# A two-layer graph attention kernel: two late loads in used tiles, late stages placed anew, the last chunk turned before it is scaled

**Trace summary.** One profiled execution on the slowest core, in us unless ns is written; L12 is line 12 of the kernel. 1 busy time (PEld: TensorE's weight loads), 2 busy tenths in 40 slices (PEclk: granted clock), 3 DMA queues, 4 the chain that ended last, 5 costly groups with the idle time before them and its releaser, 6 DMA issues.

```text
span 861.1 us, 22049 instructions; the slowest of 8 cores (853.0 to 861.1 us)
## 1 busy us (share of the span) xinstructions
PE 650.0 (75%) x9602; PEld 632.6 (73%) x9602; DVE 682.9 (79%) x933; ACT 721.2 (84%) x851; POOL 99.4 (12%) x158
## 2 busy tenths in 40 slices
PE   1488887785988589694977688985877768676893
PEld 0378787775988589694977678885877768676883
DVE  3689879959897789768987698967889697969676
ACT  0499999779787979689998999869987999588853
POOL 4321000100001000100101000010001000100110
PEclk9979999998999799988998889987989969888997
DMA  9999999999999999999999999999999999995800
GB/s 147 84 86 87 85 87 85 87 86 79 81 86 87 87 86 87 86 87 86 86 87 86 85 86 88 86 86 86 87 87 83 87 88 86 87 86 53 69 9 15
DMA packets 19252, 71.03 MB, mean 82 GB/s; under 512 B 2128, under 2 KB 2512, under 8 KB 19024
## 3 DMA queue, kind: packets, MB, share of 16 engines
q0 software_dynamic: 18432, 67.12, 93.4%
q1 hardware_dynamic: 576, 2.36, 1.0%
q10 hardware_dynamic: 144, 0.10, 0.1%
HBM read 270.63 MB, written 0.26 MB: 315 GB/s over the span
## 4 chain that ended last, share of the span: by engine, by line
ACT 36%; DVE 21%; PE 17%; DMA 13%; issue 10%; POOL 2%; ACTq 0%; DVEq 0%; SPq 0%
ACT a L545 23%; PE acc L795 12%; DMA ring<-adj 11%; DVE a L1071 5%; ACT late L580 5%; DVE a L1063 4%; ACT kept L563 3%; DVE entries L1053 2%; DMA xs<-x 2%; DVE R L1121 2%; POOL stats L429 2%; PE acc L842 1%; ACT kept L591 1%; PE S L757 1%; PE S L744 1%
## 5 line engine op out<-in xcount | busy, mean ns | idle before, releaser
L795 PE MATMUL acc<-G,a 128*128 128x130 f16 x7904 | 539.0, 230 | 104.7 <-DVE a L1071 99.4
L795 PEld LDWEIGHTS acc<-G,a 128*128 128x128 fp8e4 x7904 | 516.9, 103 | 114.2 <-DVE a L1071 101.2
L545 ACT ACTIVATE a<-srow,bigd 128x1024 uint8<-128x1024 f32 x448 | 475.3, 1142 | 26.6 <-PE acc L795 26.6
L1063 DVE TENSOR_TENSOR a<-ring,a 128x1024 uint32<-128x1024 uint32 x98 | 119.7, 1222 | 94.8 <-ACT a L545 85.2
L424 POOL DMA_DIRECT2D ring<-adj x107 | 57.3, 535 | 618.6 <-DVE a L1071 610.6
L1053 DVE TENSOR_TENSOR entries<-entries,ring 128x1024 uint32<-128x1024 uint32 x99 | 120.7, 1219 | 0.0
L1071 DVE TENSOR_TENSOR a<-ring,a 128x1024 uint32<-128x1024 uint32 x98 | 119.4, 1219 | 0.0
L817 PE MATMUL S<-late 128*128 128x130 f16 x384 | 51.1, 222 | 19.2 <-issue 19.2
L580 ACT ACTIVATE late<-srow,bigd 128x1024 uint8<-128x1024 f32 x56 | 59.5, 1138 | 0.0
L817 PEld LDWEIGHTS S<-late 128*128 128x128 fp8e4 x384 | 38.2, 100 | 20.3 <-issue 20.3
L817 PE MATMUL S<-late,kept 128*128 128x130 f16 x384 | 51.4, 224 | 0.0
(11 more groups left out here) (163 smaller groups left out, 608.5 us busy)
## 6 DMA issues: line engine op xcount, KB each, us to landing
ring<-adj POOLq DMA_DIRECT2D x107, 512.0 KB, 22.8
kept<-adj POOLq DMA_DIRECT2D x16, 512.0 KB, 59.2
late<-adj POOLq DMA_DIRECT2D x5, 512.0 KB, 94.2
xs<-x SPq DMA_DIRECT2D x1, 1792.0 KB, 15.2
xs<-x SPq DMA_DIRECT2D x1, 256.0 KB, 3.4
out<-ex SPq DMA_DIRECT2D x2, 128.0 KB, 1.8
wp<-weights ACTq DMA_DIRECT2D x1, 98.0 KB, 3.5
```

The lines of the kernel that those rows point to most:

```text
L545: r = nc.scalar.activation(to[:, b], srow_of(0, g)[:, 0:rows], ACT.Relu, bias=bigd[0][:, blocks * l + b:blocks * l + b + 1], scale=BIG)
L795: r = nc.tensor.matmul(chunk(g, k), tile[:, n, b * P:(b + 1) * P].bitcast(FP8), G0[:, near_blocks * l + n, c].rearrange("p t e -> p (t e)" ...
L1063: tts(u32(to), u32(tile), u32(to), ALU.bitwise_and).then_inc(a1_ready, 1)
```

**Starting point.**

| what | value |
|---|---|
| median of 3 runs | 865.5 us (864.68 to 867.33) |
| profiled execution: its time; span of its slowest core | 864.14 us; 861.1 us |
| spans of the 8 cores | 853.0 to 861.1 us |
| busy: PE, DVE, ACT, POOL | 650.0, 682.9, 721.2, 99.4 us |
| adjacency tiles read | 67.12 MB, DMA 93.4% of the span |
| 765:785, rate of DMA | 82 to 90 GB/s |
| 785:790, 790:795, 795:800, rate of DMA | 50, 6, 3 GB/s |
| 785:825, busy: PE, DVE, ACT | 27.9, 31.4, 31.7 of 40 us |
| pass over the `or` at 781.82 us (VectorE) | 2.1 us |

**Task.**

```python
def layer(h, adj, W, a1, a2):                 # the second layer uses W.T
    Wh = h @ W                                # 8192 x 64
    e = leaky_relu((Wh @ a1)[:, None] + (Wh @ a2)[None, :], 0.2)
    attention = softmax(where(adj > 0, e, -9e15), axis=1)     # 8192 x 8192
    return elu(attention @ Wh)

for W, a in (L0, L1):
    h = relu((x - mean(x)) / sqrt(var(x) + 1e-5))             # over 64 features
    x = x + layer(h, adj, W, a)
```

**Modification.** Loads 122 and 123 go into kept tiles 10 and 11 instead of the ring, so that the ring serves later loads sooner; the output of the checks goes to kept tile 2. The tables of the late stages, compares, masks, checks and units are changed: five units of group 6 instead of three stand among the jobs. For the last chunk TensorE turns the centred rows (not yet divided by the deviation), relu is taken of them, and the division is applied to Wh as it is copied. This works because relu commutes with a positive factor. Its share of the sum over all nodes then comes from a matmul of ones with the scaled Wh. The pass over the `or` (`odd_entries`) goes from slot 120 to the place ahead of the last group's sums, `far_entries` behind `mean_rows`, and `decide` ahead of the second half of the store.

```diff
-SIXTH = (4, 5, 6, 6, 8, 8, 10, 11, 11, 12, 13, 14, 16, 17, 18, 18, 20)
-CLOSE = (4, 4, 4, 4, 6, 6, 7, 8, 8, 8, 8, 9, 11, 11, 12, 12, 13)
-EIGHTH = (4, 4, 4, 4, 6, 6, 7, 9, 9, 9, 9, 10, 12, 12, 12, 12, 13)
+SIXTH = (5, 6, 6, 6, 7, 9, 9, 12, 12, 12, 13, 14, 15, 15, 17, 18, 19)
+CLOSE = (4, 4, 4, 4, 6, 7, 8, 9, 9, 9, 9, 10, 11, 12, 13, 13, 15)
+EIGHTH = (4, 4, 4, 5, 6, 6, 8, 9, 10, 10, 11, 12, 13, 13, 16, 17, 17)
...
-COMPARES = tuple((16 * q + 16 + a, 0) for q in range(6) for a in (9, 11)) + ((119, 1), (120, 1), (124, 1))
-MASKS = tuple((16 * q + 16 + a, 2) for q in range(6) for a in (10, 12)) + ((120, 1), (121, 1), (128, 1))
+COMPARES = tuple((16 * q + 16 + a, 0) for q in range(6) for a in (9, 11)) + ((118, 2), (120, 0), (124, 2))
+MASKS = tuple((16 * q + 16 + a, 2) for q in range(6) for a in (10, 12)) + ((120, 2), (121, 1), (127, 2))
-UNITS_LATE = {124: 2, 125: 3, 126: 4}
-CHECKS = ((120, 2), (121, 0), (121, 2), (122, 2), (123, 2), (124, 2), (126, 1), (128, 2))
+UNITS_LATE = {121: 2, 122: 3, 125: 4, 126: 5, 127: 6}
+CHECKS = ((119, 1), (121, 0), (122, 0), (122, 2), (123, 1), (125, 2), (126, 1), (129, 2))
-AHEAD_AT = (61, 63, 66, 77, 79, 92, 94, 108, 110)
+AHEAD_AT = (61, 62, 63, 73, 76, 91, 93, 108, 112)
...
+    LAST_CHUNK = MB + NG - 1
-        checked = kept[:, 11]
+        checked = kept[:, 2]
+        SPARE_PLACES = {122: 10, 123: 11}
...
+            if n in SPARE_PLACES:
+                return kept[:, SPARE_PLACES[n]]
+            return early[:, n - KEPT] if n < KEPT + EARLY else ring[:, ring_turn(n) % AHEAD]
+        def ring_turn(n):
+            return n - KEPT - EARLY - sum(spare < n for spare in SPARE_PLACES)
+        def had_place(n):
+            return max(s for s in range(n) if s not in SPARE_PLACES and s >= KEPT + EARLY and ring_turn(s) == ring_turn(n) - AHEAD)
...
-                if n >= KEPT + EARLY + AHEAD:
-                    pool.wait_ge(a2_ready, n - AHEAD + 1)
-                    if n - AHEAD >= CHECKED:
-                        pool.wait_ge(entries_checked, n - AHEAD - CHECKED + 1)
+                if n in SPARE_PLACES:
+                    pool.wait_ge(unitsL, NB * (SPARE_PLACES[n] // 2 + 1))
+                elif n >= KEPT + EARLY + AHEAD:
+                    before = had_place(n)
+                    pool.wait_ge(a2_ready, before + 1)
+                    if before >= CHECKED:
+                        pool.wait_ge(entries_checked, before - CHECKED + 1)
...
+                if m == LAST_CHUNK:                                    # copy_wh
+                    act.wait_ge(rstd_ready, m + 1)
+                    for n in range(blocks):
+                        r = nc.scalar.activation(whc[:, n, 1:F + 3], S[1][:, n * EW:(n + 1) * EW], ACT.Copy,
+                                                 scale=stats[:, 4, n:n + 1])
+                    r.then_inc(wh_copied, 1)
+                    return
...
-                pe.wait_ge(hn_ready, m + 1)
+                source = xm if m == LAST_CHUNK else hn                 # turn
+                pe.wait_ge(centred if m == LAST_CHUNK else hn_ready, m + 1)
...
-                nc.tensor.matmul(S[0][:, 0:F], hsrep[:], wstack[layer], start=True, stop=True).then_inc(csum_done, 1)
+                r = nc.tensor.matmul(S[0][:, 0:F], hsrep[:], wstack[layer], start=True, stop=(layer == 0))
+                if layer == 1:
+                    blocks = size(LAST_CHUNK)
+                    for n in range(blocks):
+                        r = nc.tensor.matmul(S[0][:, 0:F], ones[:], whc[:, n, 1:E], start=False, stop=(n == blocks - 1))
+                r.then_inc(csum_done, 1)
...
-            last_products(ENDS, (5, 6, 7, 0, 1))
-            last_products(q - 2)
+            last_products(ENDS, (7, 0, 1))
+            last_products(q - 2, range(HB))
             turn(MB + q)
             multiply(MB + q)
+            last_products(q - 2, range(HB, NB))
             earlier_sums()
...
-                if s == CHECKED:
-                    odd_entries()
...
+            odd_entries()
             sums(q)
...
             centre(MB + q)
-            far_entries()
             variance(MB + q)
             second_masks(len(PARTS) - 2)
-            normalise(MB + q)
+            sum_nodes(1)
             columns(MB + q)
...
             largest(MB + q)
-            sum_nodes(1)
             extremes(1)
             copy_csum(1)
             mean_rows()
+            far_entries()
             judge(1)
...
             put_out(0)
+            decide()
             put_out(1)
-            decide()
```

**Forecast.** Adjacency tile loads and job compute pace the kernel to about 785 us; in the last 75 us the order of work sets the waits. 865.5 - 4 (late jobs) - 1 (behind the last job) = about 860.5 us, range 855.5 to 865.5.

**Effect.** The edit saved 1.1% of the run time.

The changed kernel takes 857.0 us (855.83 to 857.9, 4 runs) against 865.5 us (864.68 to 867.33, 4 runs) for the kernel before: ratio 0.9892, 95% interval 0.9878 to 0.9907. By the medians that is 8.5 us less. The forecast was 860.5 us, 5 us less.

What follows compares the result with a forecast made beforehand.

Steps and rivals of the forecast that it cites:

- Faster, 5 us forecast: Whole kernel: from 865.5 to about 860.5 us, with chances of 0.74 faster, 0.18 within 0.3%, 0.08 slower.
- Up to about 785 us the change leaves the pace as it is: Before the last 75 us: adjacency tile stream and job compute pace the kernel, and the change leaves that as it is.
- The gap in the loads is not worth 13 us: Last loads: the DMA gap of about 13 us mostly closes, but jobs were already behind the landings, so not worth 13 us.
- Checks a slot earlier, the copy of Wh ahead of one, the pass over the or out of slot 120: about 4 us by the end of the last job: Late jobs: new places shorten VectorE's waits and take 2.1 us of the pass out of slot 120; about 4 us.
- The other side, a worse order with 868 us: Late stages: VectorE and ScalarE meet a worse order, lose those 4 us and 3 more, about 868 us; chance of slower 0.08.
- The new order behind the last job is worth 1.5 us, 1 us net: Behind the last job: sum over nodes about 1.5 us earlier, less a far pass of about 0.4 us and some tenths.
- The store's order is worth nothing: Output store at the end: its changed order was given no gain.

**Why the prediction was right in direction and range, and too small.**

- **Faster, 5 us forecast, 8.5 us measured** (865.5 to 857.0 us, ratio 0.9892, 0.9878 to 0.9907). The range of 855.5 to 865.5 us held it. The main cause of the gain is the order in which VectorE and ScalarE meet the stages of the last three groups. Its largest piece by the times, which the forecast left out, is the new table of group 6, the places of that group's stages among the jobs. With it alone put back the changed kernel takes 2.8 us more (859.8 us), and put alone on the kernel before it gives a ratio of 0.9952 (0.9927 to 0.9978), a gain of 4.6 us of 877.4 by the medians. The late tables (stages of groups 7 and 8, late compares, masks and checks) come next with 1.8 us (858.8 us); the intervals of the two overlap (0.9919 to 0.9963 and 0.9912 to 0.9956), so which of them is larger is not shown.

- **"Up to about 785 us the change leaves the pace as it is": this step failed.** I read the waits only where the loads had paused. At job 118 the changed kernel was already 4.2 us ahead by the median core (764.7 against 768.9 us). With the old table put back alone job 118 was at 768.0 us again. In the kernel before, ScalarE did the compare of a whole job (5.0 us) before group 6's exps, VectorE idled 2.28 us for them, and ScalarE then idled 1.64 us for VectorE's table. The new table puts the exps first. In all VectorE was idle for 6.6 us in the 20 us up to group 6's factors with the old table and for 3.2 us with the new one, by the median core: one wait of 3.16 us, for the copy of Wh, stands where three had been. The Trainium skill, PSUM — Partial Sum Buffer, section Engine vs sequencer instructions, says that the queues of ScalarE, VectorE and GpSimd "are strict FIFO"; the traces agree: with the old table VectorE idled 2.28 us on most cores and 3.56 us on some in front of one small stage, with the new one not at all in front of that stage, and the masks behind it moved with it.

- **"The gap in the loads is not worth 13 us": right, but by the traces it is worth something once the jobs are earlier.** The gap closed (rate 79 to 89 GB/s where it had been 3 to 50). With the loads put back it opened again, and the time rose by only 0.7 us, to 857.65 us, which its interval (0.9896 to 0.9942) does not part from the changed kernel. Jobs up to 124 were as early with late loads as with early ones. But VectorE then waited for the last tiles, 0.44 to 3.25 us in sum on each core, and the last sums of the profiled execution (the slowest of its six, 859.64 us) were 2.7 us later. In the kernel before no core waited for these tiles: its jobs were too late to need them sooner, as the forecast says.

- **"Checks a slot earlier, the copy of Wh ahead of one, the pass over the or out of slot 120: about 4 us by the end of the last job": mechanism right, size about right.** By the last sums the changed kernel is 8.4 us ahead by the median core, 4.2 us of it gained behind job 118. With the late tables put back the check of 3.7 us stood ahead of the copy again, VectorE waited 2.72 us by the median core in place of 1.13 us, and the kernel took 858.8 us, 1.8 us more. With the pass back in slot 120 it took 858.0 us, 1.0 us more, and job 121 was 1.9 us later. The loads, which the forecast gave no term of their own, add 0.7 us by the medians; the three come to 3.5 us.

- **The other side, a worse order with 868 us, did not come.** From 753 to 794 us ScalarE was busy but for 0.31 us in the changed kernel, and the check placed ahead of a compare held no mask back: that compare was done at 782.1 us, and VectorE took its masks at 783.96 us with no wait.

- **"The new order behind the last job is worth 1.5 us, 1 us net": this term was mis-sized, and the traces give it the other sign.** With all of it put back the ratio was 0.9902 (0.9873 to 0.9932) against 0.9892, which the times can't part. Both orders take 14.7 us from the last sums to the copy of the sum over nodes, and from the last sums to the end the old order takes 29.7 us and the new one 30.4 us, with no overlap between the cores of the two: it costs 0.7 us. I had counted the 1.9 us of the two units moved away, but not that TensorE would then wait 1.24 us for the last sums before its next products, nor the 0.46 us of the new products of ones and Wh.

- **"The store's order is worth nothing": wrong by some tenths, against the change, as far as the traces show.** From the copy of the sum over nodes to the end of the slowest core the changed kernel takes 15.8 us (838.8 to 854.6), the kernel before 14.9 us (846.2 to 861.1). Of this, 0.45 us lie ahead of the first half of the output (8.64 against 8.19 us), where the far pass now stands. The rest lies behind it: 7.12 against 6.75 us from the first half's start to the end. Timelines of DVE, changed kernel and then kernel before:

```profile
847.48 0.42 DVE L1264 SCALAR_TENSOR_TENSOR ex<-ex,sq 128x256 f32<-128x256 f32 x1
...
848.36 0.14 DVE L1238 CAST fast_int<-verdict 1x1 int32<-1x1 f32 x1
848.43 0.40 DVE L1264 SCALAR_TENSOR_TENSOR ex<-ex,sq 128x256 f32<-128x256 f32 x1
```

```profile
854.35 0.86 DVE L1225 SCALAR_TENSOR_TENSOR ex<-ex,sq 128x256 f32<-128x256 f32 x2
...
855.66 0.14 DVE L1199 CAST fast_int<-verdict 1x1 int32<-1x1 f32 x1
```

The second half is written out behind the decision now, and the span ends 5.8 us after it, as it ended 5.9 us after it before; so the end seems to follow the store and not the decision. With all behind the last job put back the same two stretches were 8.19 and 6.8 us by the median core, as in the kernel before, so these 0.8 us do come from the new order there. Which step of it makes the second part was read from the traces and not tried by itself.

What stays open is the size of each part. Put back one by one, the group 6 table, the late tables, the pass and the loads cost 2.8, 1.8, 1.0 and 0.7 us by the medians on the one chip, 6.3 us together, where the whole change gained 8.5 us. By the ratios, each beside its own runs of the kernel before, the same parts come to 4.2, 3.6, 2.3 and 2.3 us (12.4 us) of 9.3 us. By the end of the median core in one profiled execution each, they come to 3.0, 3.5, 1.9 and 2.7 us (11.1 us) of 7.9 us. So the parts don't add up to the whole, and a difference of 1 us between two of them means nothing. The new places of the early compares (`AHEAD_AT`) were not tried alone.

**What to carry to other kernels.**

Where each engine works through a fixed order, look for the small stage that idles its engine although its own input was ready long ago elsewhere: the other engine's part of it stands behind a long piece of work, and placing one group's stages anew, two exps ahead of a compare of 5 us among them, was worth 2.8 us here, and closing a DMA gap of 13 us 0.7 us by the medians and at most about 3 us by the traces. Before a gap in the loads is given a price, compare each tile's landing with the moment when its job could have used it, and do so again with the jobs as early as the rest of the change makes them. When work is moved off the end, check what the engine meets next: here TensorE met a wait of 1.24 us where 1.9 us of products had been.

**What the runs showed that I had not expected.**

- An idle time that the profile puts down to "issue" was a wait for another engine: 3.56 us in front of VectorE's factors in the changed kernel with the old table of group 6, ended by ScalarE's exps at 767.8 us, and gone when those came earlier.
- In the changed kernel with the loads put back, three loads issued together after the pause took about 22 us to land (793.6 to near 816 us), about 7.4 us each; in the unbroken stream of 87 GB/s a load of 524,288 bytes takes 6.0 us.
- Two chips differ by more than this change: the kernel before took 865.3 us on one and 877.4 us on another (1.4%). Only ratios to the kernel before on the same chip were compared between them.
